# A transformer block on one core: the prologue rewritten, the FFN weights made ready during the first two groups

## The diff under test

Group 0's transposes and projections go to banks of their own (`x_bank`), k is projected ahead of q, and the stacking transfers of q and k for the first half are issued half by SyncE and half by ScalarE. The reciprocal square root of the first group is put ahead of GpSimd's large memsets; the context is loaded earlier and the three low-rank inputs later. The steps that make the FFN weights move from the prologue into the blocks of groups 0 and 1, and ScalarE's wait for them goes from `NtHigh` to `LowHigh`. The fc sums per hidden unit come from the row of scales by eight single products. The diff, cut to its core:

```diff
-    if not before:
-        block0 += [(0, "Ternary", 0)]
-        block1 += [(0, "OverHalf", 2), (0, "LowWeights", 0)]
-        block2 += [(0, "OverHalf", 3), (0, "LowWeights", 1), (0, "Ternary", 1)]
-        block3 += [(0, "LowWeights", 2)]
+    if before == 0:
+        block0 += [(0, "Sums", 0), (0, "RowScale")]
+        block1 += [(0, "Sums", 1), (0, "Signs", 0), (0, "Signs", 1)]
+        block2 += [(0, "Scales"), (0, "OverHalf", 0), (0, "OverHalf", 1)]
+        block3 += [(0, "OverHalf", 2), (0, "OverHalf", 3), (0, "Ternary", 0), (0, "Inverse", 0), (0, "Inverse", 1)]
+    if before == 1:
+        block0 += [(-1, "Ternary", 1), (-1, "Inverse", 2), (-1, "Inverse", 3)]
+        block1 += [(-1, "LowWeights", 0), (-1, "LowWeights", 1)]
+        block2 = [(-1, "LowWeights", 2)] + block2
...
-    turns = [(0, name, half) for half in range(2) for name in ("XTurn", "XTHigh", "XTLow")]
+    turns = [(0, name, half) for name in ("XTurn", "XTHigh", "XTLow") for half in range(2)]
     values = [(0, name, b) for b in range(PAIRS) for name in ("XVal", "ValSum")]
...
-    return [(0, "XStats"), (0, "XRstd"), (0, "XNorm"), (0, "Weights", 0), *turns, (0, "CtxHigh"), (0, "CtxLow"),
-            (1, "XLoad"), (1, "CLoad"), (0, "Load", 0),
-            *project[0], (0, "Absolute"), (0, "Sums", 0), *project[1], (0, "RowScale"), *project[2], (0, "Inverse", 0),
-            *project[3], (0, "StackQ", 0), (0, "StackK", 0), (0, "Inverse", 1),
-            (0, "Weights", 1), (0, "Sums", 1), (0, "Inverse", 2), (0, "Scales"), (0, "Signs", 0),
-            (0, "Signs", 1), *values, (0, "Inverse", 3), (1, "XStats"), (1, "XRstd"), (0, "OverHalf", 0),
-            (0, "OverHalf", 1), (1, "XNorm")]
+    return [(0, "XStats"), (0, "XRstd"), (0, "XNorm"), (0, "Weights", 0), (0, "Ones"), (0, "CtxHigh"), (0, "CtxLow"), *turns,
+            (0, "OnesColumns"), (0, "Mask"), (1, "XLoad"), *project[2], *project[3], (0, "FirstStack", 1),
+            *project[0], *project[1], (0, "FirstStack", 0), (0, "Gates"), (0, "Weights", 1),
+            (1, "CLoad"), (0, "Load", 0), (0, "LowLoads"), (0, "Absolute"),
+            *values, (1, "XStats"), (1, "XRstd"), (1, "XNorm")]
...
-        mask_row = sb("mask_row", [GROUPS, TOK], F32)
...
+        nt_hi = sb("nt_hi", [P, DC, TOK], F32R)
+        nt_lo = sb("nt_lo", [P, DC, TOK], F32R)
...
+        mask_row = kept[0:GROUPS, 0:2, :].rearrange("p b n -> p (b n)")
+        def x_bank(g, n):
+
+            if not first_group(g):
+                return bank_x[:, :]
+            return bank_score[:, n, :] if n < 4 else bank_f[:, n - 4, :]
...
-            def stack_k(g, half):
...
-                if half == 0:
+                if first_group(g) and half == 0:
+                    sp.wait_ge(qk_biased, DC)
+                elif half == 0:
                     sp.wait_ge(qk_biased, 2 * DC * (g + 1))
-                stack(g, half, 1, k_stack, k_stacked)
+                stack(g, half, 1, k_stack, k_stacked, blocks)
+
+            def first_stack(g, which):
+
+                if which == 1:
+                    sp.wait_ge(mask_written, 16)
+                    stack_k(g, 0, range(P // DEPTH // 2))
+                else:
+                    sp.wait_ge(qk_biased, 2 * DC)
+                    stack(g, 0, 0, q_stack, q_stacked, range(P // DEPTH // 2))
+
+            def low_loads(g):
+                sp.dma_start(v_in[:, :], v).then_inc(low_loaded, 16)
+                sp.dma_start(fb_in[:, :], fast_b_t).then_inc(low_loaded, 16)
+                sp.dma_start(u_in[:, :], u_t8).then_inc(low_loaded, 16)
...
             sp.dma_start(x_in[:, :, :], x[0:SG].rearrange("b p d -> p b d")).then_inc(x_loaded, 16)
             load_weights(0)
+            sp.dma_start(c_in[:, :, :], ctx_t[:, 0:TOK].rearrange("(c p) t -> p c t", p=P)).then_inc(c_loaded, 16)
             for n, b in enumerate((bq, bk)):
-                sp.dma_start(bias_qk[:, n, :], b).then_inc(small_loaded, 16)
+                sp.dma_start(bias_qk[:, n, :], b).then_inc(bias_loaded, 16)
+            sp.dma_start(mask_in[:, :], mask.rearrange("(g s) k -> g (s k)", s=SG)).then_inc(small_loaded, 16)
             for n, s in enumerate((g_xattn, g_ffn, gate)):
                 sp.dma_start(gates[:, n:n + 1], s.partition_broadcast(P)).then_inc(small_loaded, 16)
             for tile, b in ((bias_v, bv), (bias_o, bo)):
                 sp.dma_start(tile[:, :], b.partition_broadcast(P)).then_inc(small_loaded, 16)
-            sp.dma_start(mask_in[:, :], mask.rearrange("(g s) k -> g (s k)", s=SG)).then_inc(small_loaded, 16)
-            sp.dma_start(c_in[:, :, :], ctx_t[:, 0:TOK].rearrange("(c p) t -> p c t", p=P)).then_inc(c_loaded, 16)
             load_weights(1)
             sp.dma_start(fc_in[:, :, :], w_fc_t.rearrange("(c p) n -> p c n", p=P)).then_inc(fc_loaded, 16)
             sp.dma_start(pj_in[:, :, :], w_proj_t.rearrange("(c p) n -> p c n", p=P)).then_inc(fc_loaded, 16)
-            sp.dma_start(v_in[:, :], v).then_inc(low_loaded, 16)
-            sp.dma_start(fb_in[:, :], fast_b_t).then_inc(low_loaded, 16)
-            sp.dma_start(u_in[:, :], u_t8).then_inc(low_loaded, 16)
             sp.wait_ge(mask_made, 1)
-            sp.dma_start(scratch_mask, mask_row[:, :]).then_inc(mask_written, 16)
-
-            sp.wait_ge(pool_consts, POOL_CONSTS)
-            sp.wait_ge(mask_written, 16)
+            sp.dma_start(scratch_mask, mask_row).then_inc(mask_written, 16)
+
...
                 if step == 0:
                     pe.wait_ge(abs_made, 1)
                     pe.wait_ge(consts_made, 1)
+                    pe.wait_ge(qk_biased, 2 * DC)
                     for n in range(2):
                         mm = split_product(bank_f[:, n, :], [(ones[:, :], fc_abs[:, c, n * 512:(n + 1) * 512]) for c in range(DC)])
                     mm.then_inc(sums_made, 1)
                     return
                 pe.wait_ge(abs_made, 2)
-                split_product(bank_mix[:, 0:D], [(ones[:, :], pj_abs[:, c, :]) for c in range(HC)])
+                pe.wait_ge(row_scaled, 1)
+                split_product(bank_f[:, 0, 0:D], [(ones[:, :], pj_abs[:, c, :]) for c in range(HC)])
                 for u in range(HC):
-                    split_product(bank_mix[:, D + u:D + u + 1],
-                                  [(fc_abs[:, c, u * P:(u + 1) * P], ones[:, 0:1]) for c in range(DC)])
+                    pe.matmul(bank_f[:, 0, D + u:D + u + 1], scale_row[:, u * P:(u + 1) * P], ident[:, 0:1], start=True, stop=True)
 
                 pe.wait_ge(low_loaded, 16 * LOW_LOADS)
                 for c in range(DC):
-                    mm = pe.matmul(bank_mix[:, FV_COL + c * RANK:FV_COL + (c + 1) * RANK], v_in[:, c * P:(c + 1) * P],
+                    mm = pe.matmul(bank_f[:, 0, FV_COL + c * RANK:FV_COL + (c + 1) * RANK], v_in[:, c * P:(c + 1) * P],
                                    fb_in[:, :], start=True, stop=True)
                 mm.then_inc(sums_made, 1)
...
-                else:
+                elif not first_group(g):
                     pe.wait_ge(xt_lo_made, 2 * g + 1)
                 for c in range(DC):
                     for n in range(2):
-                        mm = pe.transpose(bank_x[:, (2 * c + n) * P:(2 * c + n + 1) * P],
+                        mm = pe.transpose(x_bank(g, half)[:, (2 * c + n) * P:(2 * c + n + 1) * P],
                                           x_in[:, 2 * half + n, c * P:(c + 1) * P], ident[:, :])
...
                 hi, lo = (xt_hi, xt_lo) if which == 0 else (ct_hi, ct_lo)
+                need(pe, w_split, 1)
                 if m == 0:
                     pe.wait_ge(xt_lo_made, 2 * g + 2)
                     need(pe, vals_made, SG * g)
-                    need(pe, w_split, 1)
-                else:
+                elif not first_group(g):
                     pe.wait_ge(qk_biased, 2 * DC * g + m)
...
                 cols = slice(c * P, (c + 1) * P)
-                split_product(bank_x[:, :], [(w[:, which, k, cols], t[:, k, :])
+                split_product(x_bank(g, 2 + m), [(w[:, which, k, cols], t[:, k, :])
                                              for w, t in ((w_hi, hi), (w_lo, hi), (w_hi, lo)) for k in range(DC)]
...
-                if isinstance(g, int) and g == 0 and b == 0:
-                    pe.wait_ge(sums_read, 1)
...
                     need(pe, y_made, SG * (g - 1) + 3)
+                    if first_group(g):
+                        pe.wait_ge(sums_read, 1)
...
-            pe.wait_ge(pool_consts, POOL_CONSTS)
+            pe.wait_ge(pool_consts, IDENT_CONSTS)
...
-                if half == 0:
-                    act.wait_ge(small_loaded, 16 * SMALL_LOADS)
-                    act.activation(gates[:, 0:2], gates[:, 0:2], ACT.Tanh).then_inc(gates_made, 1)
+
+            def gates_of(g):
+                act.wait_ge(small_loaded, 16 * SMALL_LOADS)
+                act.activation(gates[:, 0:2], gates[:, 0:2], ACT.Tanh).then_inc(gates_made, 1)
+
+            def first_stack(g, which):
```

(90 more changed lines are left out.)

## The computation

```python
# x: 32 sequences x 128 tokens x 256; 16 heads of depth 16; hidden 1024; rank 16; float32
q, k, v = layernorm(x) @ Wq + bq, ctx @ Wk + bk, ctx @ Wv + bv
logits = where(mask, q k^T / sqrt(16), -inf)                 # per sequence and head
x = x + tanh(g_xattn) * (softmax(logits) @ v @ Wo + bo)
# FFN, with y = layernorm(x)
def ternary(w):                                              # once per launch
    scale = max(mean(|w|, axis=1), 1e-5)
    return clip(round(w / scale), -1, 1), scale
h = (y @ tern_fc.T) * scale_fc + gate * (y @ v.T @ fast_b.T @ u.T)
x = x + tanh(g_ffn) * ((relu(h)^2 @ tern_proj.T) * scale_proj)
```

## Where the time went without the edit

| | before |
|---|---|
| median of 3 runs (lowest to highest) | 545.15 us (542.82 to 547.63) |
| the profiled execution, its time and its span | 544.44 us, 542.6 us |
| TensorE matmul (PE) busy | 451.2 us, 83% |
| VectorE (DVE) busy | 303.6 us, 56% |
| ScalarE (ACT) busy | 253.5 us, 47% |
| GpSimd (POOL) busy | 189.0 us, 35% |
| mean granted TensorE clock | 0.915 |

### Its profile

The page is one execution under the profiler, slowest core; times in us unless marked ns, Lnnn a source line. Parts: engine busy times, 40 slices in busy tenths (PEclk is TensorE's granted clock), DMA queues, the critical chain, the costliest instruction groups (busy, mean ns, idle before and its releaser), DMA issues.

```text
span 542.6 us, 13130 instructions
## 1 busy us (share of the span) xinstructions
PE 451.2 (83%) x4968; PEld 370.9 (68%) x4968; DVE 303.6 (56%) x621; ACT 253.5 (47%) x409; POOL 189.0 (35%) x205
## 2 busy tenths in 40 slices
PE   1683584888998989898989998999899988687986
PEld 1373463766777867686778777777787777565885
DVE  4168659445556655664656556655654464326553
ACT  2440132233673557443744474447544752257534
POOL 5105143203252515251434343334333432215345
PEclk9995588556999999998999999999999998779999
DMA  6710131102210331033102310231012101200001
GB/s 220 247 41 1 51 88 35 28 17 65 78 24 21 96 101 26 22 91 93 38 22 79 100 38 20 78 98 41 21 41 61 44 22 35 66 3 1 22 21 39
DMA packets 32430, 30.31 MB, mean 56 GB/s; under 512 B 6368, under 2 KB 29944, under 8 KB 32384
## 3 DMA queue, kind: packets, MB, share of 16 engines
q1 hardware_dynamic: 32384, 29.69, 19.4%
HBM read 16.80 MB, written 4.21 MB: 39 GB/s over the span
## 4 chain that ended last, share of the span: by engine, by line
PE 55%; issue 20%; DVE 12%; ACT 6%; POOL 4%; SPq 1%; DMA 1%; ACTq 0%; DVEq 0%; POOLq 0%
PE bank_x L532 9%; PE bank_f L706 6%; PE bank_score L629 6%; PE bank_mix L645 6%; PE bank_score L607 5%; PE bank_f L733 5%; PE bank_f L734 4%; PE bank_mix L532 4%; DVE maxima L963 4%; ACT relu L838 3%; PE bank_mix L652 2%; DVE x_and_norm L1001 2%; PE bank_f L709 2%; POOL square L1077 2%; PE bank_x L564 1%
## 5 line engine op out<-in xcount | busy, mean ns | idle before, releaser
L1077 POOL TENSOR_TENSOR square<-relu 128x512 f32<-128x512 f32 (+1 forms) x72 | 75.0, 1044 | 85.7 <-ACT relu L838 84.2
L963 DVE TENSOR_REDUCE maxima<-bank_score 128x8 f32<-128x1024 f32 x64 | 77.8, 1218 | 42.3 <-PE bank_score L607 42.3
L797 ACT ACTIVATE probs<-bank_score 128x1024 f32<-128x1024 f32 x64 | 62.1, 1023 | 32.4 <-PE bank_score L629 32.2
L1020 DVE TENSOR_TENSOR sq_lo<-square,sq_hi 128x512 fp32r<-128x512 f32 (+1 forms) x72 | 46.2, 653 | 52.1 <-POOL square L1077 52.1
L1083 POOL TENSOR_TENSOR kept<-y,kept 128x256 f32<-128x256 f32 x32 | 23.8, 744 | 110.2 <-DVE y L1026 110.2
L838 ACT ACTIVATE relu<-bank_f,fc_scale 128x512 f32<-128x512 f32 (+1 forms) x72 | 45.7, 635 | 24.2 <-PE bank_f L709 23.2
L733 PE MATMUL bank_f<-pj_tern,sq_hi 128*128 128x256 f32 x200 | 52.0, 297 | 6.0 <-DVE y L1026 6.0
L607 PE MATMUL bank_score<-k_stack,q_stack 17*128 17x128 f32 x1024 | 42.1, 307 | 11.9 <-issue 11.9
L607 PEld LDWEIGHTS bank_score<-k_stack,q_stack 17*128 17x128 f32 x1024 | 35.7, 207 | 20.6 <-issue 19.8
L734 PE MATMUL bank_f<-pj_tern,sq_lo 128*128 128x256 f32 x200 | 49.6, 285 | 0.0
L706 PE MATMUL bank_f<-nt_hi,fc_tern 128*128 128x512 f32 (+1 forms) x144 | 45.9, 400 | 0.0
(11 more groups left out here) (132 smaller groups left out, 902.5 us busy)
## 6 DMA issues: line engine op xcount, KB each, us to landing
x_in<-in_x SPq DMA_DIRECT2D x8, 512.0 KB, 4.4
c_in<-in_ctx_t SPq DMA_DIRECT2D x8, 512.0 KB, 4.7
res<-in_x SPq DMA_DIRECT2D x16, 256.0 KB, 2.8
q_stack<-qk SPq DMA_DIRECT2D x128, 32.0 KB, 2.0
k_stack<-qk SPq DMA_DIRECT2D x128, 32.0 KB
out_x<-kept SPq DMA_DIRECT2D x16, 256.0 KB, 2.8
q_stack<-max_rows SPq DMA_DIRECT2D x128, 2.0 KB
fc_in<-in_w_fc_t SPq DMA_DIRECT2D x1, 1024.0 KB, 8.0
```

The lines of the kernel that those rows point to most:

```text
L797: act.activation(probs[:, 8 * t:8 * (t + 1), :].rearrange("p h t -> p (h t)"), bank_score[:, 2 * t:2 * t + 2, :].rearrange("p r n -> p (r ...
L963: dve.tensor_reduce(maxima[:, b, 0:HEADS].rearrange("p (j r) -> p r j", r=QUARTERS)[:, 2 * t:2 * t + 2, :], bank_score[:, 2 * t:2 * t + 2, ...
L1020: dve.tensor_tensor(sq_lo[:, u, cols], square[:, u % 2, cols], sq_hi[:, u, cols].bitcast(F32), ALU.subtract).then_inc(sq_lo_made, 1)
L1077: pool.tensor_tensor(square[:, u % 2, cols], relu[:, u % 2, cols], relu[:, u % 2, cols], ALU.mult).then_inc(square_made, 1)
```

## Measured

| | before | after |
|---|---|---|
| median (lowest to highest, 15 runs each) | 545.55 us (541.33 to 549.60) | 551.59 us (549.88 to 555.73) |
| the profiled execution, its time and its span | 544.44, 542.6 us | 551.59, 549.8 us |
| mean granted TensorE clock | 0.915 | 0.901 |

What follows compares the result with a forecast made beforehand. The prediction took the first 130 us as bound by a chain of waits with TensorE idle. Second score product 11 us earlier, then 11 - 3 + 4 + 5 = 17 us net, gave 528 us, between 516 and 540.

Steps and rivals of the forecast that it cites:

- the earlier root: Group 0's start: first reciprocal square root ahead of GpSimd's large memsets; the forecast gave it no term.
- -3 + 4 + 5: Groups 0 and 1, in us: second weight sums cost 3, shorter copy returns 4, higher TensorE clock returns 5.
- the second sums: Blocks 1 and 2: the second set of weight sums, moved there, costs some 3 us.
- a stalled copy: VectorE's 4.51 us copy at 86.64 us moves to group 1, need not collide with GpSimd's product; credited 4 us.
- 5 us for the clock: TensorE around 100 us: shorter pauses bring back some of the time lost at the lower clock, estimated 5 us.
- The first score product at 32 us: Start: early k, weight sums moved away and two issuing queues bring this product 10 us earlier, from 42.63 us.
- Another 5 to 7 us from group 1's normalisation: Between first two score products: reciprocals, comparisons and GpSimd's FFN weight work leave, saving another 5 to 7 us.
- the first sums: Weight sums of 5.11 us now stand on TensorE before the second score product, set against the gain there.
- The way to 551 us: Groups 0 and 1: two GpSimd products stall VectorE, 9 us; half clock costs 8 us; slower had chance 0.05.

## Looking back

### Why the prediction was wrong

The prediction was 528 us (516 to 540), faster; measured were 551.59 us against 545.55 us. Two steps failed: it put the earlier root at nothing, which costs some 0.9% and makes the kernel slower instead of equal, and it let the moved work gain 6 us in the blocks (-3 + 4 + 5), where 14.75 us were lost. The second is the greater part of the miss of 23 us.

**The main cause of the loss is the one step whose cost was not looked for: the first root ahead of GpSimd's memsets.** The prediction took the earlier root as harmless. The root gained 0.6 us, but the memsets then ran beside VectorE's normalisation of group 0, on which the first transposes wait, and that took 8.15 us instead of 1.38 us. Done alone in the old kernel, this reordering gave 549.25 against 545.2 us (1.0090, 1.0051 to 1.0130). With the memsets put back ahead of the root and everything else of the change kept, the kernel took 545.38 us, no longer distinguishable from before (1.0035, 0.9982 to 1.0089). With the weight steps put back into the rewritten prologue the kernel still took 549.18 us (1.0085, 1.0039 to 1.0132), and the normalisation 8.15 us; but there three reciprocals instead of one also stood ahead of the first row maxima, 3.2 us more, so that kernel is no proof by itself. The profile after the change shows how the collision goes: GpSimd's four operations ran on undisturbed (1.81, 1.81, 2.37, 1.95 us), and the normalisation ended only as they did. The Trainium skill (SBUF — State Buffer, section "SBUF: two separate sides") says that a VectorE instruction in a two-port mode, or one with two inputs in SBUF against a GpSimd instruction that reads SBUF, and the GpSimd instruction exclude each other from a shared pair of ports for a whole instruction. The trace agrees in its times, though it does not show the mode of an instruction: the three VectorE operations that had GpSimd work beside them (3.61, 2.42 and 1.97 us) each ended 0.14 to 0.16 us behind one of its instructions, and the fourth, alone, took 0.40 us.

What is shown of this cause is the time, in both directions, and the late start. How the loss gets from there to the end is not shown: in the kernel with only the root moved the first score product is 3.75 us late, group 1's last row maxima 1.40 us, those of groups 4 and 5 0.75 us, and those from the end of group 6 on 3.0 to 3.5 us.

**The gain did not come because the moved work cost in the blocks what it had saved in the prologue.** The prediction let the second sums cost 3 us and credited 4 us for a stalled copy and 5 us for the clock: 17 us net. With the weight steps moved alone, the first row maxima (VectorE's first use of a sequence's first score product) came 18.34 us earlier than before; the blocks of groups 0 and 1 then lost 18.7 us, and the kernel took 544.5 us (0.9982, 0.9933 to 1.0030). In the whole change the loss in the blocks was 19.5 us against a lead of 13.2 us; counted from the second sequence on, where the prediction's sum begins, the row maxima went from 8.46 us early to 6.29 us late at group 1's end, a loss of 14.75 us. Point by point:

- The first score product at 32 us, 10 us earlier: it came at 36.98 us, 5.65 us earlier. With the memsets ahead of the root it came at 31.88 us. The 10 us held but for the root.
- Another 5 to 7 us from group 1's normalisation, less 5.11 us for the first sums: the normalisation did fall from 6.36 to 2.18 us, and the second product came at 54.08 us, 8.28 us earlier, against 11 forecast.
- The second sums at 3 us: this is the term that was mis-sized first. They last 3.77 + 1.84 us, in line on TensorE, and the second block lost 7.3 us. With both sets of sums left out, but for one product of 128 columns each, the kernel took 540.98 us, 10.6 us less, nearly the 10.7 us that their rows add up to. TensorE had waits in these blocks, but the sums did not fall into them.
- The copy of 4.51 us: it became 0.17 us, but the collision with GpSimd's product moved to another normalisation (3.00 us), which with comparisons (3.61 us) and reciprocals (3.35 us) kept TensorE idle for 5.90 us. The work that VectorE took over in the blocks had no price of its own in the sum.
- 5 us from the clock: none came. Around 100 us the granted clock was 0.50, the 1.2 GHz level, in both kernels, in the first 170 us it was 0.79 before and 0.75 after, and the mean over the profiled runs fell from 0.915 to 0.901.
- The way to 551 us that the prediction named, collisions in dense blocks and half clock, gives the right number, but by luck. Of its 9 us for two GpSimd products that stall VectorE the trace shows about 3.5 us: one of two comparisons took 2.47 instead of 1.21 us and one normalisation 2.68 instead of 0.41 us. The sums in line and the collision at the memsets, which decides the sign, are not in it.

The early projection of k and the second queue worked as predicted on their own place and were worth little: the first score product starts at 33.93 us with the weight steps alone moved, and at 31.88 us with the whole change but the memsets ahead, yet the first maxima stay at 37.6 us, since these stand behind group 1's normalisation at 35.5 us.

What stays open is a part of the 19.5 us lost from the first row to group 1's end. With the sums left out 9.7 us of loss remain, at nearly the same clock in the first 170 us (0.76 against 0.75), so half is the sums. How the other half divides between VectorE's weight steps, their collisions with GpSimd and the lower clock was not measured: without any weight steps the kernel took 517.98 us, at a mean clock of 0.939. For the sign the clock is not needed: the kernel with only the root moved was slower at a clock of 0.83 in the first 170 us, against 0.79 before. A better place for the memsets, with the other parts of the change kept, was not tried beyond the old one.

### What to carry to other kernels

Work done once that runs in the shadow of a wait may be free only there; moved into a pipeline whose engines take their instructions in order, a step can cost its own duration, as the sums did (10.6 us for 10.7 us of rows). Before a long GpSimd operation is put behind a short step, look at what VectorE runs at that moment: 0.6 us gained on GpSimd put off the end of VectorE's normalisation by 4.4 us. A lead at the start is a gain only if it is still there some blocks later; read it sequence by sequence.

### What the runs showed of the hardware

A memset on GpSimd, which reads nothing, held VectorE's float32 normalisation as fully as a two-input product did: with three memsets of 1.80 us beside it the four operations took 6.32 us, with memsets and a product 8.15 us, with the product alone (2.52 us) 3.41 us, and 1.38 us alone. A run of memsets without gaps can hold one operation throughout: with three of them, the first of the four normalisations took 5.36 us and the others 0.40 us. Not every VectorE operation is held: group 0's statistics took 1.40 us beside two memsets, in the kernel before, and 1.41 us without, after the change. GpSimd's own operations did not grow by more than 0.15 us in these places.
